# Last two units' experts as a pipeline over four output banks, with the last unit's attention end issued earlier

### What does this kernel compute?

```python
def first_block(x, ...):                      # modulated linear, layer norm, 8-head attention over 512 rows
    q, k, v = ...                             # nested-width projections of the normalised rows
    attn = softmax(einsum('bhqd,bhkd->bhqk', q, k) * scale)
    return einsum('bhqk,bhkd->bhqd', attn, v) @ o_w + o_b + x

def mixing(x, s, ...):                        # per row: 16 heads of 8 values attend to each other
    kx = modulated_linear(x, s, ...).reshape(B, N, 16, 8)
    A = softmax(einsum('bnhd,bnjd->bnhj', kx, kx) / sqrt(8))
    return modulated_linear(einsum('bnhj,bnjd->bnhd', A, kx).reshape(B, N, F), s, ...)

def experts(x, Wg, bg, W1, b1, W2, b2):       # x here is the mixing's result
    gate = softmax(x @ Wg + bg)
    top, idx = top_k(gate, 2); combine_w = (top / (sum(top) + 1e-8)) spread over 8 experts
    output = 0
    for e in range(8):
        h = gelu(x @ W1[e] + b1[e])           # 128 -> 512
        y = h @ W2[e] + b2[e]                 # 512 -> 128
        output = output + y * combine_w[..., e:e + 1]
    return output

x = x + first_block(x, ...)
x = x + experts(mixing(x, ...))
```

### What does the change do?

In units 2 and 3 `up` of the first two experts is issued, and then `down` of an expert alternates with `up` of a later one; `combine_rows` and `start_output` move behind the first `down` calls; outputs rotate over four banks (`out_bank`), so that `down` waits for the output of four experts earlier. In unit 2 `mix_back`, `mix_out` and `gate_scores` of unit 3 move to expert 6, and VectorE's additions alternate with its mixing. In unit 1 the attention end of unit 3 (`reciprocals`, `attn_out`, `keys`) and the mixing end of unit 2 are issued between `up` and `down` of experts 4 to 7. VectorE does the first key products of unit 3 ahead of unit 2's gating, and GpSimd's second products wait for the first. On ScalarE the rounding copy of x2 (`x2_high`) becomes a function of its own, issued behind `mix_out` and, in unit 1, behind the last gelus.

```diff
@@ -259,6 +259,10 @@
         def value_bank(u, g):

             return MAXB if u >= 2 and g else SMALL
+
+        def out_bank(u, e):
+
+            return OUTB[e] if adds_on_pool(u) else (OUTB[0], OUTB[1], PROBB + 1, SMALL)[e % RING]
...
@@ -370,7 +374,10 @@
                 pool.wait_ge(s["K2_ok"], c + 1)
                 if c:
                     pool.wait_ge(s["prod_free"], c)
+                if 0 < c < U - 1:
                     pool.wait_ge(s["comb_ok"], c)
+                if c == U - 1:
+                    pool.wait_ge(s["first_prod"], c + 1)
                 key_products(pool, TU - 1).then_inc(s["prod_ok"], 1)
...
             second_key_products(0)
-            for c in range(U):
-                u = c - 1
-                if u >= 0 and adds_on_pool(u):
-                    add_scaled(u, RING)
-                if splits_on_pool(c):
-                    split_x2(c)
-                if u >= 0 and adds_on_pool(u):
-                    add_scaled(u, RING + 1)
-                    add_scaled(u, RING + 2)
-                if c + 1 < U:
-                    second_key_products(c + 1)
-                if u >= 0 and adds_on_pool(u):
-                    add_scaled(u, RING + 3)
+            second_key_products(1)
+            add_scaled(0, RING)
+            split_x2(1)
+            add_scaled(0, RING + 1)
+            add_scaled(0, RING + 2)
+            second_key_products(2)
+            add_scaled(0, RING + 3)
+            add_scaled(1, RING)
+            second_key_products(3)
+            split_x2(2)
+            add_scaled(1, RING + 1)
+            add_scaled(1, RING + 2)
+            add_scaled(1, RING + 3)
...
@@ -608,10 +615,15 @@
                 k = u * E + e
                 if t == 0:
                     pe.wait_ge(s["gelu_ok"], (k + 1) * FT)
-                    if k >= 2:
-                        free_output(k - 2)
+                    if adds_on_pool(u) or (e < 2 and u < U - 1):
+                        if k >= 2:
+                            free_output(k - 2)
+                    elif u == U - 1 or e >= RING:
+                        free_output(k - RING)
+                    elif e == RING - 1:
+                        pe.wait_ge(s["K2_ok"], U)
                 for f in range(FT):
-                    last = mm(PB[:, OUTB[e], t * P:(t + 1) * P], hT[:, k % RING, f, t * P:(t + 1) * P], w2[:, e, f, :],
+                    last = mm(PB[:, out_bank(u, e), t * P:(t + 1) * P], hT[:, k % RING, f, t * P:(t + 1) * P], w2[:, e, f, :],
                               start=(f == 0), stop=(f == FT - 1))
                 if t == TU - 1:
...
@@ -702,7 +714,7 @@
                     pe.wait_ge(s["glog_ok"], u + 1)
                     pe.wait_ge(s["smax_red"], ((U - 1) * H0 + GROUP) * TU)
                     free_output(u * E - 3)
-                for e in range(RING):
+                for e in range(RING if v is not None else 0):
                     for p in range(2):
...
@@ -753,54 +765,71 @@
                     values(v, 1)
                     up(u, RING + 1)
                     denominators(v)
-                    down(u, RING, 0)
-                    up(u, RING + 2)
-                    down(u, RING, 1)
-                    up(u, RING + 3)
-                    mix_back(c)
-                    down(u, RING + 1, 0)
                     if v + 1 < U:
+                        down(u, RING, 0)
+                        up(u, RING + 2)
+                        down(u, RING, 1)
+                        up(u, RING + 3)
+                        mix_back(c)
+                        down(u, RING + 1, 0)
                         pe.wait_ge(s["gelu_ok"], (u + 1) * E * FT)
                         max_scores(v + 1, 0)
-                    down(u, RING + 1, 1)
-                    mix_out(c)
-                    reciprocals(v)
-                    if v + 1 < U:
+                        down(u, RING + 1, 1)
+                        mix_out(c)
+                        reciprocals(v)
                         max_scores(v + 1, 1)
-                    down(u, RING + 2, 0)
-                    attn_out(v)
-                    gate_scores(c)
-                    if v + 1 < U:
+                        down(u, RING + 2, 0)
+                        attn_out(v)
+                        gate_scores(c)
                         max_scores(v + 1, 2)
-                    down(u, RING + 2, 1)
-                    keys(v)
-                    down(u, RING + 3, 0)
-                    if v + 1 < U:
+                        down(u, RING + 2, 1)
+                        keys(v)
+                        down(u, RING + 3, 0)
                         max_scores(v + 1, 3)
-                    down(u, RING + 3, 1)
+                        down(u, RING + 3, 1)
+                    else:
+                        down(u, RING, 0)
+                        reciprocals(v)
+                        mix_back(c)
+                        up(u, RING + 2)
+                        attn_out(v)
+                        mix_out(c)
+                        down(u, RING, 1)
+                        keys(v)
+                        up(u, RING + 3, (0,))
+                        gate_scores(c)
+                        up(u, RING + 3, (1,))
+                        for e in range(RING + 1, E):
+                            down(u, e, 0)
+                            down(u, e, 1)
                 else:
+                    up(u, 0)
+                    up(u, 1)
                     down(u, 0, 0)
                     down(u, 0, 1)
-                    up(u, RING)
+                    up(u, 2)
                     down(u, 1, 0)
+                    if u < U - 1:
+                        free_output(u * E - 1)
+                    combine_rows(u)
                     down(u, 1, 1)
-                    pe.wait_ge(s["init_ok"], u + 1)
-                    up(u, RING + 1)
-                    for p in range(2 * TU):
-                        down(u, 2 + p // TU, p % TU)
-                        if p == TU - 1:
-                            up(u, RING + 2)
-                    up(u, RING + 3)
-                    if c is not None:
-                        mix_back(c)
-                    for e in range(RING, E):
+                    up(u, 3)
+                    down(u, 2, 0)
+                    start_output(u)
+                    down(u, 2, 1)
+                    for e in range(3, E):
+                        if e + 1 < E - 1:
+                            up(u, e + 1)
+                        if e == E - 2 and c is not None:
+                            mix_back(c)
                         down(u, e, 0)
+                        if e + 1 == E - 2:
+                            up(u, E - 1)
+                        if e == E - 2 and c is not None:
+                            mix_out(c)
                         down(u, e, 1)
-                        if c is not None:
-                            if e == RING:
-                                mix_out(c)
-                            if e == RING + 1:
-                                gate_scores(c)
+                        if e == E - 2 and c is not None:
+                            gate_scores(c)

         @block.scalar
...
@@ -959,10 +991,10 @@
                         max_rows(5)
                     if e == 2:
                         combine_rows(u)
+                        if v is None and c is not None:
+                            mix_exp(c)
                     if e == 3:
                         start_output(u)
-                        if v is None and c is not None:
-                            mix_exp(c)
                 if v is not None:
                     probs(v, range(0, 2))
                     max_rows(pieces_of(v)[1])
@@ -973,12 +1005,21 @@
                     take_values(v, 0)
                     take_values(v, 1)
                     gelus(u, RING + 1)
-                    gelus(u, RING + 2)
-                    gelus(u, RING + 3)
-                    scale_output(u, RING)
-                    mix_back(c)
-                    spread_reciprocals(v)
-                    mix_out(c)
+                    if v + 1 == U:
+                        spread_reciprocals(v)
+                        mix_back(c)
+                        gelus(u, RING + 2)
+                        mix_out(c)
+                        scale_output(u, RING)
+                        gelus(u, RING + 3)
+                    else:
+                        gelus(u, RING + 2)
+                        gelus(u, RING + 3)
+                        scale_output(u, RING)
+                        mix_back(c)
+                        spread_reciprocals(v)
+                        mix_out(c)
+                    x2_high(c)
                     scale_output(u, RING + 1)
                 else:
...
+                dve.wait_ge(s["K2_ok"], u + 1)
+                key_products(v_, 0).then_inc(s["first_prod"], 1)
+                dve.wait_ge(s["first_prod"], u + 1)
+                chain[0] += 1
+                sum_keys(0).then_inc(s["dve_chain"], 1)
+
```

(89 more changed lines are left out.)

### What does the profiler show before the change?

One profiled execution on the slowest core, in us unless ns is written; L12 is line 12 of the kernel. 1 busy time (PEld: TensorE's weight loads), 2 busy tenths in 40 slices (PEclk: granted clock), 3 DMA queues, 4 the chain that ended last, 5 costly groups with the idle time before them and its releaser, 6 DMA issues.

```text
span 245.4 us, 4539 instructions
## 1 busy us (share of the span) xinstructions
PE 221.4 (90%) x1781; PEld 183.4 (75%) x1781; DVE 168.6 (69%) x350; ACT 137.7 (56%) x292; POOL 42.0 (17%) x33
## 2 busy tenths in 40 slices
PE   2998877899988986999999999999999997989995
PEld 2478744336864864789699878969988996979994
DVE  1586979866679789798918899893279895610122
ACT  2046800772392254487967668795888844584520
POOL 8520057700410000400003140000335000000000
PEclk9999999999999999899999999999999999999999
DMA  6941772170000000000000000000000000000000
GB/s 158 362 187 30 206 201 80 41 304 0 5 1 3 0 0 4 0 1 4 0 3 0 0 4 23 3 0 3 0 1 25 0 0 3 0 23 3 0 3 21
DMA packets 6959, 10.44 MB, mean 43 GB/s; under 512 B 850, under 2 KB 6170, under 8 KB 6682
## 3 DMA queue, kind: packets, MB, share of 16 engines
q1 hardware_dynamic: 6938, 10.15, 13.0%
HBM read 6.43 MB, written 0.52 MB: 28 GB/s over the span
## 4 chain that ended last, share of the span: by engine, by line
PE 55%; DVE 31%; issue 3%; ACT 3%; SPq 3%; DMA 2%; POOL 2%; DVEq 0%; ACTq 0%; POOLq 0%
PE PB L614 20%; DVE nmax L1073 10%; PE PB L508 4%; PE PB L594 4%; PE PB L498 4%; DVE weighted L1158 3%; PE PB L596 3%; PE PB L595 3%; PE PB L480 3%; DVE weighted L1145 3%; SPq L288 3%; DVE early L1119 2%; DVE early L220 2%; POOL early L220 2%; PE PB L413 1%
## 5 line engine op out<-in xcount | busy, mean ns | idle before, releaser
L915 ACT ACTIVATE hT<-PB,early_in 128x256 f32<-128x256 f32 x128 | 50.9, 474 | 29.4 <-PE PB L596 29.1
L614 PE MATMUL PB<-w,hT 128*128 128x128 f32 x512 | 65.1, 277 | 0.4 <-DVE xT L1225 0.4
L614 PEld LDWEIGHTS PB<-w,hT 128*128 128x128 f32 x512 | 60.9, 192 | 2.1 <-issue 0.4
L1073 DVE TENSOR_REDUCE nmax<-PB 128x1 f32<-128x512 f32 x64 | 40.3, 684 | 14.7 <-PE PB L480 14.3
L594 PE MATMUL PB<-x2h,w1h 128*128 128x256 f32 x128 | 40.9, 320 | 2.6 <-ACT hT L915 1.3
L847 ACT ACTIVATE pT<-PB 128x512 f32<-128x512 f32 x64 | 34.7, 594 | 14.9 <-PE PB L498 14.7
L595 PE MATMUL PB<-x2l,w1h 128*128 128x256 f32 x128 | 36.0, 281 | 0.0
L596 PE MATMUL PB<-x2h,w1l 128*128 128x256 f32 x128 | 35.9, 281 | 0.0
L1225 DVE SCALAR_TENSOR_TENSOR xT<-PB,comb,xT 128x128 f32<-128x128 f32 x48 | 14.6, 346 | 25.7 <-PE PB L614 25.3
L594 PEld LDWEIGHTS PB<-x2h,w1h 128*128 128x128 f32 x128 | 24.5, 191 | 6.3 <-ACT hT L915 4.1
L435 PE MATMUL PB<-ones 128*128 128x128 f32 x170 | 25.4, 278 | 0.9 <-DVE parts L1034 0.9
(11 more groups left out here) (146 smaller groups left out, 286.3 us busy)
## 6 DMA issues: line engine op xcount, KB each, us to landing
pT<-in_w SPq DMA_DIRECT2D x1, 2048.0 KB, 10.4
w<-in_w SPq DMA_DIRECT2D x1, 2048.0 KB
hT<-parts SPq DMA_DIRECT2D x12, 128.0 KB, 2.5
qst<-parts SPq DMA_DIRECT2D x6, 128.0 KB, 2.4
kst<-parts SPq DMA_DIRECT2D x6, 128.0 KB, 2.4
late_in<-in_late SPq DMA_DIRECT2D x1, 718.0 KB, 7.1
pT<-in_cut SPq DMA_DIRECT2D x3, 192.0 KB, 6.5
xT<-in_xT SPq DMA_DIRECT2D x2, 256.0 KB, 4.4
```

What stands on the lines that cost most here:

```text
L614: last = mm(PB[:, OUTB[e], t * P:(t + 1) * P], hT[:, k % RING, f, t * P:(t + 1) * P], w2[:, e, f, :], start=(f == 0), stop=(f == FT - 1))
L915: go(hT[:, k % RING, f, :], PB[:, HIDB + f // 2, (f % 2) * UT:(f % 2 + 1) * UT], ACT.Gelu_apprx_tanh, bias=early_in[:, EARLY["b1"]][:, e * ...
L1073: v_.tensor_reduce(nmax[:, u, i, h:h + 1], max_psum(u, h, i), AX.X, ALU.max, negate=True).then_inc(s["smax_red"], 1)
```

### How long did it take before?

| what | value |
| --- | --- |
| time, median of 3 runs | 247.32 us (246.93 to 248.32) |
| profiled execution: its own time, and its span | 247.24 us, 245.4 us |
| TensorE busy (matmul) | 221.4 us, 90% |
| TensorE weight load busy | 183.4 us, 75% |
| VectorE busy | 168.6 us, 69% |
| ScalarE busy | 137.7 us, 56% |
| GpSimd busy | 42.0 us, 17% |
| mean granted TensorE clock | 0.993 |

### Did it help?

The edit saved 1.3% of the run time.

The changed kernel takes 244.39 us (243.80 to 245.97, 15 runs) against 247.41 us (246.10 to 249.31, 15 runs) for the kernel before. The ratio is 0.9867, with a 95% interval of 0.9842 to 0.9893, or about 3.3 us less.

What follows compares the result with a forecast made beforehand. TensorE was taken as the bound in units 2 and 3, held up at known places; -1.9 - 1.6 + 0.5 + 0.3 = -2.7 us, a rebuild gave -3.6, so -3.2 was taken: 244.1 us, range 242.3 to 246.2.

Steps and rivals of the forecast that it cites:

- the mixing wait: Unit 2, TensorE's 1.45 us wait for the mixing plus 0.17 and 0.20 us for output banks: should mostly go, -1.6 us.
- the alternation: Units 2 and 3, `down` between `up` calls hides gelus: 1.55 and 1.9 us lost, 0.8 us per unit stays, -1.9 us.
- a second estimate of -3.6 us: Whole kernel: a tighter rebuild of the whole order gave -3.6 us; -3.2 us was then taken.
- the first step: Units 2 and 3: earlier keys and key products that no longer collide bring the mixing forward by 5 to 8 us.
- Unit 1's end: End of unit 1, no idle TensorE time: reciprocals moved close behind the denominators add about +0.5 us.
- ScalarE's table loads at the start of unit 3: Start of unit 3, on ScalarE: table loads cost perhaps 0.3 us.
- One way to a slower kernel: Unit 1's attention chain and additions awaiting the late output start both stall TensorE 2 to 3 us: 249.0 us; slower: 0.06.
- The collision of the key products: Unit 3's keys, ready at 179.4 us: VectorE's key products take 3.73 us beside GpSimd's.

### Why the kernel became faster, and where the prediction held

The main cause is the mixing wait in unit 2. Before, TensorE stood idle for 1.45 us ahead of the mixing transposes of unit 3. The `down` of experts 4 and 5 were issued behind these transposes, and the additions that empty the two output banks stood behind the mixing on VectorE, so neither order nor banks let TensorE go on. Two more `down` waited for their output banks, 0.17 us right behind the transposes and 0.20 us earlier:

```profile
196.18 2.02 PE L614 MATMUL PB<-w,hT 128*128 128x128 f32 x16 [0.20 <-DVE xT L1225]
```

These idle times add up to 1.82 us, but counted from start to start the three places were held up by about 1.6, 0.4 and 0.3 us, 2.3 us together, as the records of successive matmuls overlap. Moving the transposes two experts later and rotating the outputs over four banks let TensorE run the `down` of experts 4 and 5 meanwhile. These two edits alone, on the kernel before, took unit 2 from 32.62 to 30.20 us, 2.42 us of the 3.4 us by which the span fell, and the time to 245.87 us against 247.64. The late transposes without the four banks do not do it: on the kernel before they took 249.29 us, with a wait of 2.06 us in a new place, and the whole change with two banks took 249.16 us. The four banks without the late transposes were not run; as TensorE issues the transposes ahead of the `down` calls, they could not have shortened the wait for the mixing itself, and their worth in that place is estimated at no more than the 0.4 us of the hold-up right behind the transposes.

The second cause is the alternation of `up` and `down`. With four `up` calls in a row put back in the changed kernel, unit 2 takes 0.70 us and unit 3 0.89 us more, and the kernel 246.14 us. Unit 2 then takes 30.37 us, no less than the 30.20 us with the late transposes and four banks alone, so behind four `up` calls in a row the new order of additions and the earlier keys show no gain in unit 2. The early attention end costs 0.45 us in unit 1 and gives back 0.21 us in unit 2. Taken one at a time these parts add up to 2.4 + 1.6 - 0.2 = 3.8 us, not 3.4, so they overlap by some 0.4 us. Counted from the kernel with the late transposes and four banks alone, the rest of the change is worth 0.53 us in unit 2 and 0.84 us in unit 3.

Point by point:

- It was predicted that the kernel becomes faster by 3.2 us, to 244.1 us with a range of 242.3 to 246.2. It became 244.39 us, 3.3 us less by the ratio. That the number came so near is in part luck: the terms added up to -2.7 us, and -3.2 us was taken between this and a second estimate of -3.6 us whose working is not shown. Term by term, the mixing wait was worth 0.8 us more than forecast, the alternation 0.3 us less, and a cost of 0.3 us did not arise, which makes -3.5 us of the -2.7 us.
- `up` calls that wait for gelus were said to cost 1.55 us in unit 2 and 1.9 us in unit 3, of which 0.8 us per unit would stay: -1.9 us. From first `up` to first `down` the change takes 3.73 and 3.77 us, against 2 x 1.42 = 2.84 unhindered, so 0.9 us per unit stayed. Put back alone, the old order costs 1.6 us. The mechanism held and the term was 0.3 us too large, or 0.5 us if its worth is taken as the 0.53 and 0.84 us by which units 2 and 3 of the whole change are shorter than with the late transposes and four banks alone.
- The mixing wait was said to go for -1.6 us. The reason given was that earlier keys and key products that no longer collide bring the mixing forward by 5 to 8 us, that the later start of the output gives much of this back, and that the transposes stand two experts later. The wait went, but the first step failed: nothing of the 5 to 8 us arrived. Keys came 4.9 us earlier, and the mixing ended 24.9 us into unit 2 instead of 23.9 us. The mixing's exp stands on ScalarE, in issue order, behind the gelus of the fourth expert (before) or the third (after) and a table load. Before, ScalarE was ready for it 0.43 us ahead of VectorE, so earlier keys could bring exp forward by no more than that. It started 11.2 us into unit 2 before and 9.9 us after the change, which puts it one expert's gelus earlier. What VectorE gained ahead of exp, it lost in a wait of 4.03 us, and 2.13 us more for the accumulator's late start. With the attention end of unit 1 put back in its old place the changed kernel still took 244.45 us; with that early place as the only edit, the kernel before took 248.81 us against 247.84. What removed the wait was the later place of the transposes, which the prediction named last, and the four banks, which it gave no share. The term was sized by the idle time of 1.82 us, while the three places were held up by 2.3 us from start to start; the two edits measured -2.4 us.
- Unit 1's end, with the reciprocals moved close behind the denominators, was said to cost 0.5 us. It cost 0.45 us, 0.34 us of it as a wait of `reciprocals` for ScalarE's copy.
- ScalarE's table loads at the start of unit 3 were said to cost 0.3 us. After the change the first gelus of unit 3 start right behind the second load, 1.33 us after the first `up` (210.44 to 211.77 us). Before, where ScalarE was done with its loads 0.8 us ahead of the first `up`, they started 1.32 us after it (212.89 to 214.21 us). So the loads cost 0.01 us.
- One way to a slower kernel was named: the attention chain in unit 1 and the additions behind a late start of the output stop TensorE for 2 to 3 us. The chain held it up by 0.34 us only. The additions do stop it where the banks are missing, for 2.58 us in unit 2 when the changed kernel has two banks. Four banks are what keeps that away.

The collision of the key products was read rightly, though it moved no end. Before, GpSimd's products ran from 182.81 us for 2.60 us and VectorE's took 3.73 us from 182.89 us, to 186.62 us; one after the other they would end at 182.81 + 2.60 + 1.35 = 186.76 us. Apart from GpSimd, VectorE's take 1.35 us. The Trainium skill, "SBUF — State Buffer", section "Who interferes with whom", says that the pair of ports which the two engines share is an exclusive lock; the rows agree with it.

The exp's place costs table loads as well, 1.28 us each in the rows on either side of exp. The Trainium skill, "ScalarE: Activation LUTs", section "What ACT_TABLE_LOAD costs", gives 1283 ns for the load and about 1380 ns of drain with it, 2.66 us a switch. The trace has the 1.28 us but no such drain: after the change the load starts at 189.40 us and exp at 190.69 us, and the next load at 191.35 us, right behind exp. The measurement decides.

### What carries over to other kernels?

When TensorE waits for a slow VectorE chain that also holds output banks, move the consumer of the chain later and give the outputs more banks in the same step; here the later place without the banks only moved the wait (249.29 us against 245.87 us with both). Before work is moved ahead to feed a chain sooner, follow the chain through every in-order queue: here 5 us of earlier keys ended in a 4 us wait for an exp that stood behind gelus on ScalarE. And size a wait by the distance from start to start, not by the idle time alone, the more so on a TensorE that is 90% busy: `up` calls started 1.97 us apart instead of 1.42, with 0.26 us or nothing shown as idle between them, and the idle 1.82 us around the mixing were worth 2.4 us.

### What was unexpected of the hardware?

In the changed kernel with two output banks, TensorE stood idle for 2.58 us in unit 2. The granted clock then fell to the 1.2 GHz level for some 3 us, about 1 us after TensorE had begun again, and this cost 1.64 us more. So a stall's price can be more than its length, and here the cost of the clock hid a wait that was to come later.

The length of the idle stretch alone does not tell whether the clock falls. In the profile of the kernel before, it fell after 1.95 us of idle at 97 us; in that of the changed kernel it did not fall after 1.94 us at the same place, but did after 1.50 us at 33 us. And with the late transposes as the only edit, 2.06 us of idle in unit 2 were followed by no fall. What decides between them no run here shows.
